# Two dense attentions: own staging and buffers for each early unit, two units ahead of the one placed, half of the values among the early units and half in the exchange of maxima

### Which function is being tuned?

```
x = x + sparse_and_local(ln(x));  x = x + ffn0(ln(x))
x = x + dense_b(ln(x));           x = x + ffn0(ln(x))      # rope on q, k; no mask
x = x + lightning(ln(x));         x = x + ffn1(ln(x))
x = x + dense_c(ln(x));           x = x + ffn1(ln(x))      # causal mask

dense: q, k, v = split(x @ W_in (+ b_in)); probs = softmax(q @ k.T / 4); out = (probs @ v) @ W_out
```

### What was edited?

Four things change in both dense attentions. Each early unit has its own pair of staging tiles, and in b its own buffers for the rotation. All four early projections stand before the first selection, and VectorE and ScalarE rotate two units ahead of the one that is placed. In b, as in c before, VectorE places every second pair of heads. The values' first half stands behind the second selection, the second half behind the transposed maxima; the other places in PE's order move with that.

```diff
-    PROJECT_AT = {0: (4, 0), 1: (4, 1), 4: (5, 0), 5: (5, 1), 10: (6, 0), 11: (6, 1), 14: (7, 0), 15: (7, 1)}
-    VALUES_AT = {2: (0, 0), 3: (0, 1), 8: (1, 0), 9: (1, 1)}
-    SELECT_AT = {6: (4, 0), 7: (4, 1), 12: (5, 0), 13: (5, 1), 18: (6, 0), 19: (6, 1)}
-    SELECT_IN = {2: (7, 0), 3: (7, 1)}
+    PROJECT_AFTER = {1: (4, 0), 3: (4, 1), 5: (5, 0), 6: (5, 1), 11: (6, 0), 12: (6, 1), 17: (7, 0), 18: (7, 1)}
+    STACK_AFTER = {9: (4, 0), 10: (4, 1), 14: (5, 0), 15: (5, 1), 20: (6, 0), 21: (6, 1)}
+    STACK_IN = {1: (7, 0), 2: (7, 1)}
+    TURN_AFTER = 16
...
-        STAGES = [tuple(wide[i % 2][:, c * BANK:(c + 1) * BANK] for c in range(2)) for i in range(6)]
+        STAGES = [tuple(st[:, last - i, 0, c * BANK:(c + 1) * BANK] for c in range(2)) for i in (0, 1, 2, 3, 0, 1)]
...
+        fresh = [arena[:, i, 0:BANK] for i in range(SOON)]
+        crossed = [arena[:, i, BANK:2 * BANK] for i in range(SOON)]
...
+            value_bias(0)
             late_unit(4)
-            value_bias(0)
             late_unit(5)
+            late_unit(6)
             value_bias(1)
-            late_unit(6)
             late_unit(7)
...
@@ tensor @@
-            for i in range(SOON + 1):
-                if i < SOON:
-                    project(i, 0)
-                    project(i, 1)
-                if i >= 1:
-                    stack(i - 1, range(PAIRS))
-            for e in range(DUE[0]):
-                piece(e)
-                if e == TURN_AFTER:
+            for i in range(SOON):
+                project(i, 0)
+                project(i, 1)
+            for i in range(SOON):
+                stack(i, range(PAIRS))
+                if i == 1:
+                    values(0, 0)
+                    values(0, 1)
+            for pair in range(DUE[0] // 2):
+                piece(2 * pair)
+                piece(2 * pair + 1)
+                if pair == TURN_AFTER:
                     maxima(0)
...
+                    values(1, 0)
+                    values(1, 1)
...
@@ vector @@
-                if i >= 2:
-                    dve.wait_ge(low_ready, i - 1)
-                nc.vector.scalar_tensor_tensor(rotated[:, i % 2], ps[:, bank, :], bias_cols[:, first:first + 1], rope[:, 0, cols],
+                nc.vector.scalar_tensor_tensor(fresh[i], ps[:, bank, :], bias_cols[:, first:first + 1], rope[:, 0, cols],
                                                ALU.add, ALU.mult)
...
-            for i in range(SOON + 1):
+            for i in range(SOON + 2):
                 if i < SOON:
                     soon_unit(i)
-                if i >= 1 and causal:
-                    place(i - 1)
+                if i >= 2:
+                    place(i - 2)
@@ scalar @@
-            for i in range(SOON + 1):
+            for i in range(SOON + 2):
                 if i < SOON:
                     soon_unit(i)
-                if i >= 1:
-                    place(i - 1, (0, 2) if causal else range(PAIRS))
+                if i >= 2:
+                    place(i - 2, (0, 2))
+            take_values(0)
             take_over(4)
-            take_values(0)
...
             maxima(0)
+            take_values(1)
             take_over(7)
```

More of the change, by code:

```diff
@@ L1558, in attend @@
     PAIRS = 4
-    PROJECT_AT = {0: (4, 0), 1: (4, 1), 4: (5, 0), 5: (5, 1), 10: (6, 0), 11: (6, 1), 14: (7, 0), 15: (7, 1)}
-    VALUES_AT = {2: (0, 0), 3: (0, 1), 8: (1, 0), 9: (1, 1)}
-    SELECT_AT = {6: (4, 0), 7: (4, 1), 12: (5, 0), 13: (5, 1), 18: (6, 0), 19: (6, 1)}
-    SELECT_IN = {2: (7, 0), 3: (7, 1)}
+    PROJECT_AFTER = {1: (4, 0), 3: (4, 1), 5: (5, 0), 6: (5, 1), 11: (6, 0), 12: (6, 1), 17: (7, 0), 18: (7, 1)}
+    STACK_AFTER = {9: (4, 0), 10: (4, 1), 14: (5, 0), 15: (5, 1), 20: (6, 0), 21: (6, 1)}
+    STACK_IN = {1: (7, 0), 2: (7, 1)}
+    TURN_AFTER = 16
     def placed_by(i, pair):
-        if causal and i < SOON and pair % 2:
+        if i < SOON and pair % 2:
             return placed_too, i * PAIRS // 2 + pair // 2 + 1
-        return placed, (i * PAIRS // 2 + pair // 2 + 1 if causal and i < SOON else
-                        i * PAIRS + pair + 1 - (SOON * PAIRS // 2 if causal else 0))
+        return placed, i * PAIRS // 2 + pair // 2 + 1 if i < SOON else i * PAIRS + pair + 1 - SOON * PAIRS // 2
     PARTS = [(g, n) for g in range(H // GROUP) for n in ((1, 0) if causal else (0, 1))]
@@ L1645, in on_diagonal @@
         return causal and j >= PER * n
-    def slot_of(e):
-        return e // 2 if e % 2 else None
-    TURN_AFTER = LAST_PIECE[0] + 1
     BANKS_OF, BEFORE, holder = {}, {}, {}
@@ L1663, in project_takes @@
         takes(("unit", i), *range(first, first + (1 if causal else 2)))
-    for i in range(SOON + 1):
-        if i < SOON:
-            project_takes(i)
-        if i >= 1:
-            for pair in range(PAIRS):
-                takes(("select", (i - 1) * PAIRS + pair), pair)
+    for i in range(SOON):
+        project_takes(i)
+    for i in range(SOON):
+        for pair in range(PAIRS):
+            takes(("select", i * PAIRS + pair), pair)
+        if i == 1:
+            takes(("values", 0), PROJ, PROJ + 1)
     early = 0
@@ L1674, in attend @@
         early += 1
-        if e == TURN_AFTER:
+        pair = e // 2 if e % 2 else None
+        if pair == TURN_AFTER:
             takes(("x", 0), early % EARLY_RING)
             early += 1
[L1678 to L1686, removed]
+            takes(("values", 1), PROJ, PROJ + 1)
+        if pair in PROJECT_AFTER and PROJECT_AFTER[pair][1] == 0:
+            project_takes(PROJECT_AFTER[pair][0])
+        if pair in STACK_AFTER:
+            i, part = STACK_AFTER[pair]
+            for p in (2 * part, 2 * part + 1):
+                takes(("select", i * PAIRS + p), 6 + p % 2)
     takes(("out", 0), OUT)
@@ L1693, in attend @@
                      ("st", b * GROUP + 2), ("st", b * GROUP + 3), *(("piece", e) for e in other_pieces(b))]
-        if b in SELECT_IN:
-            i, part = SELECT_IN[b]
+        if b in STACK_IN:
+            i, part = STACK_IN[b]
             ring += [("select", i * PAIRS + 2 * part), ("select", i * PAIRS + 2 * part + 1)]
@@ L1796, in _ @@
                 for i in range(SOON):
-                    low(i, rotated[:, i % 2])
+                    low(i, fresh[i])
+            value_bias(0)
             late_unit(4)
-            value_bias(0)
             late_unit(5)
+            late_unit(6)
             value_bias(1)
-            late_unit(6)
             late_unit(7)
@@ L1840, in values @@
                     for e, (xs, ws, k) in enumerate(passes):
-                        mm = nc.tensor.matmul(ps[:, PROJ + part, t % 2 * D:(t % 2 + 1) * D], xs[:, k, t * P:(t + 1) * P],
+                        mm = nc.tensor.matmul(ps[:, bank_of("values", half) + part, t % 2 * D:(t % 2 + 1) * D], xs[:, k, t * P:(t + 1) * P],
                                               ws[:, k, QK:3 * D], start=(e == 0), stop=(e == len(passes) - 1))
@@ L1887, in maxima @@
                 mm.then_inc(m_turned, 1)
-            for i in range(SOON + 1):
-                if i < SOON:
-                    project(i, 0)
-                    project(i, 1)
-                if i >= 1:
-                    stack(i - 1, range(PAIRS))
-            for e in range(DUE[0]):
-                piece(e)
-                if e == TURN_AFTER:
-                    maxima(0)
[L1899 to L1905, removed]
+            for i in range(SOON):
+                project(i, 0)
+                project(i, 1)
+            for i in range(SOON):
+                stack(i, range(PAIRS))
+                if i == 1:
+                    values(0, 0)
[3 more added lines that the diff above has]
+                piece(2 * pair + 1)
+                if pair == TURN_AFTER:
+                    maxima(0)
+                    values(1, 0)
+                    values(1, 1)
+                if pair in PROJECT_AFTER:
+                    project(*PROJECT_AFTER[pair])
+                if pair in STACK_AFTER:
+                    i, part = STACK_AFTER[pair]
                     stack(i, (2 * part, 2 * part + 1))
@@ L1964, in soon_unit @@
                 cols = slice(half * BANK, (half + 1) * BANK)
-                if i >= 2:
-                    dve.wait_ge(low_ready, i - 1)
-                nc.vector.scalar_tensor_tensor(rotated[:, i % 2], ps[:, bank, :], bias_cols[:, first:first + 1], rope[:, 0, cols],
+                nc.vector.scalar_tensor_tensor(fresh[i], ps[:, bank, :], bias_cols[:, first:first + 1], rope[:, 0, cols],
                                                ALU.add, ALU.mult)
-                nc.vector.scalar_tensor_tensor(rotated[:, 2], ps[:, bank + 1, :], bias_cols[:, 6 + first:7 + first],
+                nc.vector.scalar_tensor_tensor(crossed[i], ps[:, bank + 1, :], bias_cols[:, 6 + first:7 + first],
                                                rope[:, 1, cols], ALU.add, ALU.mult).then_inc(qk_read, 1)
                 dve.wait_ge(qk_read, i + 1)
```

(14 more changed lines are left out.)

### What does the profiler show before the change?

The page is one execution under the profiler, slowest core; times in us unless marked ns, Lnnn a source line. Parts: engine busy times, 40 slices in busy tenths (PEclk is TensorE's granted clock), DMA queues, the critical chain, the costliest instruction groups (busy, mean ns, idle before and its releaser), DMA issues. The chain is left out here.

```text
span 1490.9 us, 27911 instructions
## 1 busy us (share of the span) xinstructions
PE 1336.3 (90%) x9166; PEld 996.4 (67%) x9166; DVE 931.8 (63%) x2863; ACT 890.5 (60%) x2574; POOL 548.3 (37%) x947
## 2 busy tenths in 40 slices
PE   2599999999999999977899998898697988999788
PEld 1499999999999776864444444794464855555466
DVE  3698988989888254374689982332375355677231
ACT  2399999999999115214577776324773423557631
POOL 2466666666665132353300002351121422123333
PEclk9799999999999999988789999998897998679999
DMA  4010000100000202000000000003001000000000
GB/s 159 2 33 18 30 18 16 32 16 22 25 17 2 85 3 73 1 8 1 1 2 2 2 2 1 1 1 102 1 2 43 1 8 1 2 2 3 2 1 29
DMA packets 20501, 28.61 MB, mean 19 GB/s; under 512 B 4129, under 2 KB 17329, under 8 KB 20145
## 3 DMA queue, kind: packets, MB, share of 16 engines
q1 hardware_dynamic: 20400, 27.32, 5.7%
HBM read 26.00 MB, written 1.05 MB: 18 GB/s over the span
## 5 line engine op out<-in xcount | busy, mean ns | idle before, releaser
L2142 ACT ACTIVATE arena<-ps 128x512 f32<-128x512 f32 (+3 forms) x384 | 184.5, 584 | 59.4 <-PE ps L1876 59.2
L1995 DVE TENSOR_REDUCE btlow<-ps 128x1 f32<-128x512 f32 x256 | 159.4, 683 | 46.6 <-PE ps L1867 46.5
L825 ACT ACTIVATE h_probs<-h_probs,h_recip 128x256 f32<-128x256 f32 (+7 forms) x256 | 102.4, 452 | 6.6 <-DVE h_recip L668 4.6
L747 POOL TENSOR_TENSOR h_rs<-h_ms,a_power 128x2 f32<-128x2 f32 x128 | 91.2, 712 | 10.0
L742 POOL TENSOR_TENSOR xn<-xn,h_cross 128x128 f32<-128x128 f32 x128 | 64.0, 500 | 65.5 <-DVE h_cross L649 65.5
L1867 PE MATMUL ps<-btst 48*128 48x512 f32 x256 | 82.6, 467 | 3.1 <-ACT btst L2105 0.8
L639 DVE TENSOR_TENSOR h_qkv<-ps,a_bias 128x384 f32<-128x384 f32 x128 | 70.7, 552 | 21.5 <-PE ps L550 21.5
L799 ACT ACTIVATE h_probs<-kept,h_negmax,h_rs 128x256 f32<-128x256 f32 (+1 forms) x128 | 75.5, 590 | 10.6 <-DVE xn L688 7.4
L816 ACT ACTIVATE xn<-h_qkv 128x128 f32<-128x128 f32 x256 | 77.2, 312 | 4.3 <-DVE h_qkv L639 4.3
L550 PE MATMUL ps<-a_wh,xl 128*128 128x384 f32 x256 | 78.1, 386 | 0.9 <-PEq L287 0.9
L959 PE MATMUL ps<-xh,f_gul 128*128 128x512 f32 x224 | 73.4, 410 | 5.7 <-PEq L2168 2.4
(11 more groups left out here) (416 smaller groups left out, 3653.7 us busy)
## 6 DMA issues: line engine op xcount, KB each, us to landing
a_w<-in_wqkv SPq DMA_DIRECT2D x16, 384.0 KB, 3.2
a_bias<-in_bqkv SPq DMA_DIRECT2D x16, 192.0 KB, 3.3
a_wo<-in_wo SPq DMA_DIRECT2D x1, 2048.0 KB, 9.2
arena<-in_w_gu SPq DMA_DIRECT2D x4, 512.0 KB, 9.1
i_gu<-in_wq_gu SPq DMA_DIRECT2D x1, 1408.0 KB, 6.1
arena<-in_b_win SPq DMA_DIRECT2D x1, 1280.0 KB, 6.7
x<-in_x SPq DMA_DIRECT2D x1, 1024.0 KB, 5.3
kept<-in_w_dn SPq DMA_DIRECT2D x1, 1024.0 KB, 7.6
```

The costliest lines, as they stand in the source:

```text
L747: nc.gpsimd.tensor_tensor(rs[:, n % T, :], ms[:, n % 2, :], half_power[:], ALU.pow).then_inc(rstd_ready, 1)
L825: ins = nc.scalar.activation(probs[:, m % 2, c0:c1], probs[:, m % 2, c0:c1], ACT.Copy, scale=recip[:, m % 2, j:j + 1])
L1995: nc.vector.tensor_reduce(tops[:, h, t, c:c + 1], scores, AX.X, ALU.max).then_inc(piece_read, 1)
L2142: nc.scalar.activation(probs[b % PROBS][:, e, c0:BANK], ps[:, bank_of("st", i), c0:BANK], ACT.Exp, scale=float(DH) ** -0.5).then_inc(exp_r ...
```

### How long did it take before?

| | before |
|---|---|
| median of 3 runs | 1491.47 us (1487.58 to 1493.43) |
| profiled execution, its own time | 1492.61 us |
| its span | 1490.9 us |
| PE busy over the span | 1336.3 us (90%), granted clock 0.926 |
| DVE, ACT, POOL busy | 931.8, 890.5, 548.3 us |
| b: 656 to 683 us, early units | PE busy 18.39 of 27.00 us, DVE 10.17, ACT 10.95; clock 0.82 |
| b: 728 to 870 us, mostly steps | PE busy 137.81 of 142.00 us; clock 0.90 |
| c: 1214 to 1232.4 us, early units | PE busy 12.66 of 18.40 us, DVE 9.73, ACT 8.11; clock 0.81 |
| c: 1232.4 to 1268 us, pieces and late units | PE busy 29.80 of 35.60 us, DVE 21.65; clock 0.84 |
| c: 1268 to 1380 us, mostly steps | PE busy 106.05 of 112.00 us; clock 0.81 |

### Did it help?

The kernel needs nearly the same time, 0.28% more.

The changed kernel takes 1496.62 us (median of 20 runs, 1489.28 to 1498.87), the kernel before 1491.41 us (20 runs, 1486.74 to 1497.21). The ratio is 1.0028, 95% interval 1.0015 to 1.0041: slower by about 4 us.

What follows compares the result with a forecast made beforehand. PE was taken to set the pace by its order as well as its work, so savings ahead of the steps move the end equally. 8 us in b plus 2 in c minus 1 gave 9 saved: 1482.5 us, between 1475 and 1489.

Steps and rivals of the forecast that it cites:

- The failed step: In c, the 38.0 us from first piece to first step should shrink by 4.5 us.
- its way to the other side: Both attentions: denser PE gets half clock longer, late GpSimd chain delays first steps; 1495 us; slower by over 0.5%: chance 0.05.
- c's early units: In c, values and unit 0's placing before unit 3's rotation start the first piece some 2.5 us later than 1232.43.
- the late work in c: Late projections, selections and values' second half in c: new places save waits, within the 4.5 us shrink; no separate size.
- the 1.5 expected: In b, early units end about 1.5 us sooner, with shared placing and rotation two ahead, though holding two parts of values.
- The stretch of pieces: In b, first piece to first step, 49.2 us: 3.2 us saved by values leaving, some 3 from waits and half clock.
- the sum for b: In attention b, the savings in early units and from first piece to first step come to 8 us.
- The loss in the first steps: In each attention, unit 7's selection, one step sooner, waits for its low part: up to 1 us.
- the late chain over GpSimd: In both attentions, second half's bias ahead of unit 7 holds first steps back; part of the 1495 us case.

### Why the prediction failed

The forecast was a gain of 9 us: 8 in the unmasked attention b, 2 in the causal attention c, 1 lost in the first steps. Measured was a loss of about 4 us, ratio 1.0028 (1.0015 to 1.0041).

**The main cause is half clock in the causal attention c.** With c alone changed the kernel took 1500.39 us, 7.2 us more than the kernel before by the ratio to runs beside it, 1.0048; with b alone changed it took 1489.12 us, 3.9 us less by the ratio, 0.9974. From c's first projection to its first step 53.8 us became 64.5. Of these 10.7 us 6.1 lie in the stretch from the first piece to the first step, where the granted clock fell from 0.82 to 0.58. Then 3.5 us came back in the steps.

**The failed step: that c's stretch from first piece to first step would shrink from 38.0 us by 4.5.** It grew to 44.1 us. PE's idle time in it hardly changed (38.0 - 31.1 = 6.9 us before, 44.1 - 37.7 = 6.4 us after). Its busy time rose from 31.1 to 37.7 us although 24 matmuls of the values had left, because the granted clock fell from 0.82 to 0.58: 37 us at half clock instead of 13.7. In page "TensorE: Matmul & The Clock Gate", section "HAM oscillation — how this bites in real kernels", the Trainium skill counts half of the time at half clock as extra time; by that rule, (37 - 13.7) / 2 = 11.7 us as an estimate. The trace agrees roughly: 6.6 us more busy time and 3.2 us of values that left are 9.8 us. The forecast had named half clock as its way to the other side, at a chance of 0.05 and for both attentions alike. No term of its sum held it, and of the 4.5 us only the 3.2 us of the values had rows behind them, in b.

That PE did not wait more but ran slower is read from these busy and idle times. A kernel with the same order, in which only PE's first projection in c waits 3.2 us longer, confirms a part of it: the clock in this stretch is 0.67, the busy time 35.0 us for the same work, the stretch 42.3 us instead of 44.1, and the kernel is no slower than the changed one (1496.96 us). The other 4.3 us over the kernel before rest on the busy and idle times alone. What brings the half clock on is not settled. With the first half of the values moved back between the pieces the clock is 0.78, with the late work moved back 0.74, and the kernels take 1493.09 and 1492.88 us (ratios 0.9998 and 1.0014, the second not clear of the changed kernel's). So neither part alone brings the long stretch.

**Mis-sized: c's early units.** The first piece was expected 2.5 us later, for the values and for the placing of unit 0 ahead of unit 3's rotation. It came 4.6 us later (20.4 us against 15.8). Most of that is not the values: with the early units changed and no values among them it is 18.8 us, 3.0 us later, with 2.1 us more idle time of PE and 0.8 us more busy time at a clock of 0.68 instead of 0.81. Selections share four banks and each waits for the one before to be placed, some 2.5 us; the old order hid the last two projections in those waits, the new one puts them ahead of the first selection, which starts 8.7 us after the first projection instead of 5.4. With the values among the early units and a clock of 0.84 the first piece comes after 18.9 us. The changed kernel needs 1.5 us more, with the same idle time (4.3 us in both) and a clock of 0.75, which fell in the midst of the values.

**Mis-sized: the late work in c.** Apart from the clock the new late places were thought to save waits. PE's idle time there is 6.9 us before and 6.4 us after. With the first half of the values back between the pieces, so the same work as before, it is 7.5 us, and the other 3.5 us by which that stretch is longer (42.1 us instead of 38.0) are busy time, at a clock of 0.78. The late places saved next to no wait.

**Half right: b.** The wait ahead of the fourth selection fell from 3.20 to 1.69 us, and the early units gained 0.8 us of the 1.5 expected. With the early units changed and no values among them they took 24.7 us, as long as before (24.6), at a lower clock (0.78 instead of 0.85). The stretch of pieces was to shrink by 6.2 us: the values' 3.2 and some 3 from waits and half clock. It shrank by 3.3, and its idle time only from 7.6 to 6.9 us. In the profile b gained 7.9 us as forecast, but 3.8 of them in the steps, where the clock rose from 0.94 to 0.97. That gain was not in the forecast, so that the sum for b was met by luck. Against the old b in the kernel with c alone changed (253.8 us) the gain is 4.1 us: 1.0 in the early units, 0.6 in the pieces, 2.5 in the steps. The timed gain is 3.9 us (1.6 to 6.1), half of what was forecast. Between b and c some of it goes again: that stretch takes 301.9 and 302.0 us with the new b, 300.5 and 301.4 with the old.

**The loss in the first steps did not come.** Unit 7's selection one step sooner was to cost up to 1 us in each attention (the sum took 1 us for both). PE did not wait for unit 7's low part in either; its longest wait ahead of that selection is 0.43 us, and VectorE ended it. Nor did the late chain over GpSimd hold the first step back: the wait ahead of it was 1.32 us in both attentions, 2.24 and 1.08 us before, and ScalarE's placing ended it. From first step to last product c took 129.1 us instead of 132.6, at a clock of 0.88 instead of 0.85.

The range, 1475 to 1489 us, was therefore missed by 7.6 us.

Two things stay open beside what brings the half clock on. In all seven changed kernels the unchanged work between 490 and 501 us runs at half clock (0.53 in the changed kernel), and in the one profile of the kernel before it does not (1.00); between these two that is 4.2 us. If that holds for every execution, each change pays it ahead of b, and b's order is worth more than its timed 3.9 us. And the kernel with the late work moved back in c alone has, in its profile, a c as short as before (185.3 us against 186.4 from first projection to last product), but no gain in the median.

### What carries over to other kernels?

Where PE runs between its two clocks, time won by filling its waits may be lost to the clock, so read busy time and granted clock of a stretch together: here the same work with more busy time went with a lower clock, and more idle time came from dependences. Moving projections ahead of a chain of selection and placing helps only if they do not already fit into the waits of that chain; in c they did, and the move cost 3.0 us, 2.1 of them idle. And a change to two similar stages is worth timing in each alone: here one gained 3.9 us and the other lost 7.2.

### What was not expected of the hardware?

In the changed kernel's c PE stayed at half clock for at least 30 us on end. The windows of 6 us, of the kernel after:

```profile
1236.00:1242.00 6.00, 5.18 (x15) 3.08 (x14) 3.42 (x11) 1.80 (x3) 3.14 (x2) 0.50 0.00 0
1242.00:1248.00 6.00, 5.64 (x15) 3.18 (x14) 3.80 (x11) 0.69 (x1) 0.33 (x1) 0.50 0.00 0
1248.00:1254.00 6.00, 5.19 (x17) 2.56 (x17) 4.07 (x13) 1.92 (x4) 0.00 (x0) 0.50 0.01 3
1254.00:1260.00 6.00, 5.54 (x14) 3.13 (x16) 3.19 (x11) 1.82 (x4) 1.27 (x1) 0.50 0.00 0
1260.00:1266.00 6.00, 5.33 (x22) 2.53 (x21) 3.28 (x13) 3.43 (x6) 0.70 (x1) 0.50 0.00 0
```

PE was busy 26.9 of these 30 us, and its longest wait in them was 0.67 us, so that no long wait kept the clock down. The stretch repeats to 0.1 us where the order and the start in c are the same, and part of it gives way to a shift of 3.2 us ahead of it.

The same kernel meets the clock differently from run to run. Of the 20 runs of the changed kernel the two with a mean clock of 0.928 and 0.929 took 1489.3 us, the twelve with 0.923 or 0.922 between 1495.1 and 1498.9 us. In page "TensorE: Matmul & The Clock Gate", section "What's actually happening", the Trainium skill says that one kernel can run different numbers of matmuls cold (at half clock), by the gate's phase when it starts. The runs show such a difference from run to run, 6 to 10 us here; that the phase is its cause no run shows.
